# Exponentials without a bias operand, and a new plan for VectorE's share of them

## What was changed

Three things change. The exponential on ScalarE loses its bias operand and the tile `lnp` is gone; `POLY_SHIFT`, the constant that VectorE adds to its scores before it splits them into exponent and mantissa, becomes 6.207302235 instead of 6, so that VectorE's tiles carry the scale themselves. The number of chunks on VectorE stays 40, but the slots in which their products are due move (`OFF`: 20 to 16 and, in block 3, 26 to 20; the first segment of block 1 has 25), and the order of the side work around them changes. The pacing model counts VectorE's backlog into the slot at which a result is noted as ready, takes longer slots for the first 16, and lets TensorE run less far behind (`PE_LAG`).

```diff
-OFF = {1: [(8, 20), (24, 28)], 2: [(8, 20), (24, 28)], 3: [(8, 26)]}
+OFF = {1: [(8, 16), (24, 28)], 2: [(8, 16), (24, 28)], 3: [(8, 20)]}
 OFFS = [[] if k == 0 else OFF[k] for k, _, _, _ in SEGS]
+OFFS[len(SEGS) - 24] = [(8, 25), (24, 28)]
...
-POLY_SHIFT = 6
-POLY_SCALE = (1 + POLY[0] + POLY[1]) * (1 + POLY[2] + POLY[3])
+POLY_SHIFT = 6.207302235
...
+QUERIES_IN = [[], [], [], [], [0, 1, 2], [3], [4, 5], [6, 7]]
...
+        if k < LAST:
+            rest = [("Q", k + 1, c) for c in QUERIES_IN[i]] + parts[i]
+        elif i < 4:
+            rest = parts[2 * i] + parts[2 * i + 1]
+        else:
+            rest = [...][i - 4]                      # as before
         seg = len(SEGS) - 24 + p
-        o += [("E", OFF_NO[seg, j], h) for j in range(p > 0, len(OFFS[seg])) for h in range(2)]
-        o += [("Q", k + 1, i)] if k < LAST else []
...
-        o += [("E", OFF_NO[seg + 1, 0], h) for h in range(2)] if p < 23 and OFFS[seg + 1] else []
+        here = [("E", OFF_NO[seg, j], h) for j in range(p > 0, len(OFFS[seg])) for h in range(2)]
+        ahead = [("E", OFF_NO[seg + 1, 0], h) for h in range(2)] if p < 23 and OFFS[seg + 1] else []
+        late = rest[0][0] not in ("s2", "fo")
+        o += here + rest[:late] + ahead + rest[late:]
...
+FIRST_SLOT = 140
-PE_LAG = 25
+PE_LAG = 10
...
-        at[name, value] = now[0] + later
+        at[name, value] = now[0] + later + (dve_lag / SLOT if name in ("sev", "exv", "nrm", "agg") else 0)
...
+        slot = SLOT if g >= 16 else FIRST_SLOT
...
-            if pe_lag + t + switch + PIECE - SLOT > (PE_LAG if g >= 14 else 75):
+            if pe_lag + t + switch + PIECE - slot > PE_LAG:
                 break
...
-                    if n + 1 < len(USES) and USES[n + 1][0] == "op":
+                    if USES[n + 1][0] != "s2":
                         late.append(li)
...
-                sc.activation(ptu[:, g % NPT, :], sps[g % 2][:], AF.Exp, bias=lnp[:],
+                sc.activation(ptu[:, g % NPT, :], sps[g % 2][:], AF.Exp,
                               scale=0.125 / SCORE_SCALE).then_inc(ex, 1)
...
-            e.memset(lnp[:], math.log(POLY_SCALE) - POLY_SHIFT * math.log(2.0))
```

More of the change, by code:

```diff
@@ L119, in later_order @@
             parts = output_parts(k - 1)
-        seg = len(SEGS) - 24 + p
-        o += [("E", OFF_NO[seg, j], h) for j in range(p > 0, len(OFFS[seg])) for h in range(2)]
-        o += [("Q", k + 1, i)] if k < LAST else []
[L124 to L132, removed]
-        o += [("E", OFF_NO[seg + 1, 0], h) for h in range(2)] if p < 23 and OFFS[seg + 1] else []
+        if k < LAST:
[3 more added lines that the diff above has]
+        else:
+            rest = [[("op", 12, 0), ("op", 12, 1), ("op", 13, 0), ("op", 13, 1)],
+                    [("s2", 3, 0)],
+                    [("fo", t, h) for t in (12, 13) for h in range(2)],
+                    [("oq", t, h) for t in (14, 15) for h in range(2)]][i - 4]
+        seg = len(SEGS) - 24 + p
+        here = [("E", OFF_NO[seg, j], h) for j in range(p > 0, len(OFFS[seg])) for h in range(2)]
+        ahead = [("E", OFF_NO[seg + 1, 0], h) for h in range(2)] if p < 23 and OFFS[seg + 1] else []
+        late = rest[0][0] not in ("s2", "fo")
+        o += here + rest[:late] + ahead + rest[late:]
     return o + [("ot", LAST, NHP - 1)]
@@ L179, in pace @@
     now = [-2]
+    pe_lag = dve_lag = 0
     def note(name, value, later=0):
-        at[name, value] = now[0] + later
+        at[name, value] = now[0] + later + (dve_lag / SLOT if name in ("sev", "exv", "nrm", "agg") else 0)
         if name in ("trd", "otd"):
@@ L208, in force @@
         return n
-    pe_lag = dve_lag = 0
     for g in range(-2, NG + 1):
         now[0] = g
+        slot = SLOT if g >= 16 else FIRST_SLOT
         forced = 0
@@ L248, in pace @@
             switch = 0
-        pe_lag = max(0, pe_lag + t - SLOT)
-        room = SLOT + (20 if g + 1 in SEG_AT else 115)
+        pe_lag = max(0, pe_lag + t - slot)
+        room = slot + (20 if g + 1 in SEG_AT else 115)
         while head["dve"] is not None and ok(head["dve"][0], 1) and dve_lag + head["dve"][1] <= room:
@@ L254, in pace @@
             run("dve", dve, "dve")
-        dve_lag = max(0, dve_lag - SLOT)
+        dve_lag = max(0, dve_lag - slot)
     return counts, moves
@@ L339, in build_nc @@
         warm = sbuf("warm", [128, 1], F32)
-        lnp = sbuf("lnp", [128, 1], F32)
         r2t = r1t[:, 4]
```

## What the kernel has to compute

```python
r  = layernorm(x)                                   # eps 1e-5, per row of 1024
q  = einsum('bnd,hkd->bnhk', r, query_proj)         # 16 heads of 64
k  = einsum('bmd,dk->bmk', r, key_proj)             # one key and value head
v  = einsum('bmd,dv->bmv', r, value_proj)           # for all 16 query heads
p  = softmax(einsum('bnhk,bmk->bnhm', q, k) / 8)
x1 = x + einsum('bnhv,dhv->bnd', einsum('bnhm,bmv->bnhv', p, v), output_proj)
s  = einsum('btd,dm->btm', layernorm(x1), Win) + bin_        # m = 64
g  = einsum('btmh,mh->btm', relu(s[..., None] * W1 + b1), W2) + b2
out = x1 + einsum('btm,md->btd', g, Wout) + bout
```

## The kernel as it stood

| what | value |
|---|---|
| time, median of 3 runs | 1083.51 us (1082.74 to 1086.61) |
| the profiled execution's own time | 1085.42 us |
| its span on the slowest core | 1083.9 us (cores 1077.0 to 1083.9) |
| ScalarE busy | 1007.7 us, 93% |
| TensorE busy | 935.5 us, 86% |
| VectorE busy | 630.1 us, 58% |
| GpSimd busy | 74.8 us, 7% |
| chain that ended last | ScalarE 55%, TensorE 23%, issue 14%, VectorE 5% |
| mean granted TensorE clock, slowest core | 0.960 |

### Profiler output for the unedited kernel

The page is one execution under the profiler, slowest core; times in us unless marked ns, Lnnn a source line. Parts: engine busy times, 40 slices in busy tenths (PEclk is TensorE's granted clock), DMA queues, the critical chain, the costliest instruction groups (busy, mean ns, idle before and its releaser), DMA issues.

```text
span 1083.9 us, 29056 instructions; the slowest of 8 cores (1077.0 to 1083.9 us)
## 1 busy us (share of the span) xinstructions
PE 935.5 (86%) x11484; PEld 486.3 (45%) x11484; DVE 630.1 (58%) x914; ACT 1007.7 (93%) x1003; POOL 74.8 (7%) x151
## 2 busy tenths in 40 slices
PE   4799889999798899898888898897889988897785
PEld 4445555544444444444444444444444444444442
DVE  4546666523467535768875546568873377356515
ACT  2699999999999999999999999899999999999981
POOL 3212112100000000000010000000010000000000
PEclk9999999999989899999999898899999998999995
DMA  8414345400200000000130000000131001310101
GB/s 203 110 31 120 97 121 125 109 2 2 35 7 16 16 14 9 16 2 6 46 123 17 16 6 11 16 6 7 45 119 26 15 16 65 103 25 7 45 2 39
DMA packets 46290, 48.70 MB, mean 45 GB/s; under 512 B 35152, under 2 KB 35280, under 8 KB 46160
## 3 DMA queue, kind: packets, MB, share of 16 engines
q1 hardware_dynamic: 38352, 27.71, 9.6%
q0 software_dynamic: 7520, 18.62, 6.7%
q10 hardware_dynamic: 288, 0.52, 0.1%
HBM read 35.70 MB, written 8.39 MB: 41 GB/s over the span
## 4 chain that ended last, share of the span: by engine, by line
ACT 55%; PE 23%; issue 14%; DVE 5%; POOL 1%; DMA 1%; DVEq 0%; SPq 0%; POOLq 0%; ACTq 0%
ACT ptu L980 55%; PE ob L567 7%; PE spa L817 4%; PE spb L817 4%; PE sda L530 2%; PE sdb L530 2%; PE sdb L497 1%; DVE lnst L589 1%; DVE lnst L593 1%; DVE oacc L644 1%; PE sda L497 1%; POOL rstd L1003 1%; DMA xbuf<-x_own 1%; DVE xbuf L668 1%; PE ob L580 0%
## 5 line engine op out<-in xcount | busy, mean ns | idle before, releaser
L980 ACT ACTIVATE ptu<-spa,lnp 128x1024 bf16<-128x1024 f32 x492 | 602.4, 1224 | 17.3 <-PE spa L817 16.8
L980 ACT ACTIVATE ptu<-spb,lnp 128x1024 bf16<-128x1024 f32 x492 | 602.7, 1225 | 15.5 <-PE spb L817 15.0
L567 PE MATMUL ob<-vab,ptu 128*128 128x65 bf16 x7872 | 402.0, 197 | 1.2 <-ACT ptu L980 0.9
L567 PEld LDWEIGHTS ob<-vab,ptu 128*128 128x128 bf16 x7872 | 294.9, 99 | 213.2 <-issue 213.2
L817 PE MATMUL spa<-qt,k2t 64*128 64x512 bf16 x984 | 201.0, 392 | 53.3 <-ACT ptu L980 34.8
L817 PE MATMUL spb<-qt,k2t 64*128 64x512 bf16 x984 | 198.9, 391 | 50.3 <-ACT ptu L980 37.5
L817 PEld LDWEIGHTS spa<-qt,k2t 64*128 64x128 bf16 x984 | 57.9, 93 | 155.6 <-issue 151.1
L817 PEld LDWEIGHTS spb<-qt,k2t 64*128 64x128 bf16 x984 | 57.6, 93 | 150.2 <-issue 142.4
L885 DVE TENSOR_TENSOR oacc<-oacc,ob 128x520 f32<-128x520 f32 x52 | 36.2, 696 | 95.7 <-PE ob L567 95.7
L1001 POOL TENSOR_SCALAR lnve<-lnmv 128x1 f32<-128x1 f32 x48 | 18.0, 374 | 665.4 <-DVE lnmv L595 665.4
L702 DVE SCALAR_TENSOR_TENSOR r1t<-oacc 128x1024 bf16<-128x1024 f32 x40 | 49.0, 1226 | 6.8 <-DVE oacc L697 6.4
(11 more groups left out here) (135 smaller groups left out, 702.0 us busy)
## 6 DMA issues: line engine op xcount, KB each, us to landing
xbuf<-x_own SPq DMA_DIRECT2D x16, 512.0 KB, 5.7
xbuf<-x_oth SPq DMA_DIRECT2D x16, 512.0 KB, 4.3
out<-xbuf POOLq DMA_DIRECT2D x14, 512.0 KB, 3.2
xbuf<-x_own POOLq DMA_DIRECT2D x12, 512.0 KB, 7.3
wqb<-wq POOLq DMA_DIRECT2D x8, 256.0 KB, 8.0
xtra<-x_own SPq DMA_DIRECT2D x4, 512.0 KB, 6.3
xtra<-wp POOLq DMA_DIRECT2D x8, 256.0 KB, 4.5
ot<-on SPq DMA_TRANSPOSE x38, 2.3
```

What stands on the lines that cost most here:

```text
L567: r = te.matmul(osum[:, hd, c * 65:(c + 1) * 65], ptu[:, g % NPT, hd * 512 + c * 128:hd * 512 + (c + 1) * 128], vab[:, CHUNKS[s][i], :], s ...
L980: sc.activation(ptu[:, g % NPT, :], sps[g % 2][:], AF.Exp, bias=lnp[:], scale=0.125 / SCORE_SCALE).then_inc(ex, 1)
```

## On the chip

New time over old: 0.9302, so faster.

The change made the kernel faster: the ratio to the kernel before is 0.9302, 95% interval 0.9269 to 0.9336. The kernel before took 1084.7 us beside it.

A forecast was written before the change was run, and what follows sets the result against it. ScalarE was taken to set the pace through the attention loop. 1083.5 us less 97 for the bias operand, plus 18 of new waits, gave 1004 us, range 983 to 1042 us, with chance 0.93 of faster.

The forecast's parts named there:

- The main cause: ScalarE's attention loop: every exponential loses its bias operand, 975 x 0.10 us = 97 us at most off the path setting the end.
- The price of one operand: Exponentials on ScalarE: 0.10 us each for the bias operand, read against copies of the same size without bias.
- waits would give back part of it: ScalarE's waits for score matmuls, 40 to 1055 us: grow from 27 to about 45 us, giving back 18 us.
- The forecast's own way to end slower: Loop: operand fetch hidden, 1.00 us stays, earlier deadlines make scores wait behind VectorE some 10 us: 1094 us; slower had chance 0.02.
- the prediction's reason: TensorE in the loop: nearly full, 98% of 918 us, so lumps of projection work hold up scores; part of the 18 us.
- the new deadlines and pacing are worth nothing: VectorE's moved tile deadlines and the new pacing: add no work, VectorE busy 595 of 1015 us, priced at nothing.

## Looking back

### Why the prediction was right, and where its terms were off

In what follows, the plan is all of the change but the operand: the moved deadlines of VectorE's chunks, the order of the side work and the new pacing of the model.

**The main cause was the one that was forecast.** The loop is a row of 984 exponentials on ScalarE, and each one had a bias operand, a 128x1 tile. Without it two exponentials start 0.905 us apart instead of 0.997: 984 x 0.092 = 90.5 us on the path that sets the end. With the bias operand taken out of the kernel before, its scale moved into the polynomial's shift and the plan left as it was, the time fell from 1086 to 1017 us (ratio 0.9366); with it put back into the changed kernel, as a tile of zeros, the time was 1085.2 us, that of before. With a second operand read from a tile the distance rose to 1.09 us and the time to 1166.2 us. So the operand alone makes 6.3 of the 7.0 per cent.

**A better granted clock is not the cause.** The mean granted TensorE clock of the slowest core rose from 0.960 to 0.975 with the change. With the operand put back it was 0.978 and the time was that of before; with the operand alone taken away it was 0.964 and the time 1017 us.

**The Trainium skill's price agrees.** The Trainium skill, page "ScalarE: Activation LUTs", section "What ACT_TABLE_LOAD costs", gives about 93 ns for each 128x1 pointer operand. The distances here with none, one and two operands, 0.905, 0.997 and 1.09 us, differ by 92 and about 93 ns. The Trainium skill says it of the time that an instruction takes; these runs add that the price stays when the instructions follow without a gap.

**The price of one operand was read 8 ns too high.** The prediction took 0.10 us, from copies that stood 0.90 us apart and exponentials that started 1.00 to 1.01 us apart. In stretches without a wait it is 0.997 and 0.905 us. Over the loop that overstated the gain by about 7 us.

**That waits would give back part of it was right, the size was about twice too large, and the reason was only half of it.** The prediction let ScalarE's waits in the steady part grow by 18 us, from 27 to 45 us, because lumps of projection work would hold up scores. They grew by 8.5 us to 35.8 us (over the whole loop by 10.6 us, from 31.8 to 42.4). The loop closes with that: 1028.7 - 90.5 + 10.6 = 948.8 us, and 948.5 was measured. But of the 42.4 us, 17.4 stand directly behind VectorE: TensorE waited 17.0 us in six places for a chunk that VectorE had not finished, 2.2 us before. The plan brought that: with the plan and the operand put back the wait was 13.0 us, with the operand gone and the plan left as it was 2.8 us. The forecast's own way to end slower had such a wait in it, with some 10 us for the earlier deadlines; its sum had nothing for it. With the plan left as it was, the prediction's reason showed instead: 185 exponentials began 0.03 to 0.4 us late, against 83 in the changed kernel, and a lower limit on how far TensorE may run behind, changed alone, brought such short slips down from 169 to 95.

**That the new deadlines and pacing are worth nothing was wrong.** They add no work, as the prediction said, and with the operand in place they made no difference that can be measured (ratio 0.9986). Once the exponentials are faster, they are worth some 8 us (1017.2 to 1009.3 us on one chip). In the traces they shorten the loop by 962.1 - 948.5 = 13.6 us and give 3.9 us of it back at the end.

**The end got longer, which was not priced.** After the last exponential the changed kernel needs 33.4 us instead of 29.6. Its timeline there (start us, us, engine, line, operation, out<-in, shapes, count) shows what had no place in the loop any more:

```profile
974.60 1.03 PE L535 MATMUL sda<-xtra,ot 128*128 128x512 bf16 x4
...
975.46 1.46 PE L535 MATMUL sdb<-xtra,ot 128*128 128x512 bf16 x6
...
977.06 1.46 PE L535 MATMUL sda<-xtra,ot 128*128 128x512 bf16 x6
...
978.35 1.46 PE L535 MATMUL sdb<-xtra,ot 128*128 128x512 bf16 x6
```

These 22 matmuls of the output projection ran inside the loop before: there the last of their kind started at 1052.0 us, and the last exponential ended at 1054.26 us. The end was as long, 33.6 us, with the operand put back, and 29.5 us with the operand alone taken away, so it belongs to the plan.

**The sum.** Forecast: 1083.5 - 97 + 18 = 1004 us. Measured from the two traces: 1083.9 - 90.5 + 10.6 + 3.8 = 1007.8, span 1007.6 us. Three small errors, 7 us too much gain, 7 us too much given back and 4 us of the end, nearly cancel: that the forecast came within 5 us of the measured 1009 us is in part luck. The way to end slower that the prediction named, in which the operand's cost is hidden between exponentials that follow without a gap and the 1.00 us stays, fell with the measured distance of 0.905 us.

### What to carry to other kernels

When one engine runs the same instruction a thousand times without a gap, compare its start-to-start distance with that of another instruction of the same size in the trace: here a plain copy, 0.90 us apart, pointed at the 0.09 us of each exponential that were its bias operand, and a run with the operand alone taken away settled it. A constant that only rescales one of two parts can be folded into the other part. When the limiting engine is made faster, plan the others again for the new slot, because a plan that changed nothing before can then be worth something: here nothing with the slow exponentials and some 8 us with the fast ones. Measure the constants of such a plan together: with the operand gone, the limit on how far TensorE may run behind, lowered from 25 to 10 without the rest, cost 50 us (1067.9 against 1017.2 us).

### What the runs showed of the hardware that was not expected

**The recorded length of an exponential is not its cost.** In a row of exponentials without waits it grows by some 10 ns from one to the next, from 1.02 to 1.20 us, and then stays there, while the starts stay 0.905 us apart at first and about 0.92 us at 1.20. A row in the changed kernel (start us, us):

```profile
746.42 1.02 ACT L985 ACTIVATE ptu<-spa 128x1024 bf16<-128x1024 f32 x1
747.33 1.03 ACT L985 ACTIVATE ptu<-spb 128x1024 bf16<-128x1024 f32 x1
...
759.08 1.19 ACT L985 ACTIVATE ptu<-spa 128x1024 bf16<-128x1024 f32 x1
760.00 1.20 ACT L985 ACTIVATE ptu<-spb 128x1024 bf16<-128x1024 f32 x1
```

From the first to the last of these are 15 distances, (760.00 - 746.42) / 15 = 0.905 us each. So the mean length depends on how long the rows are. With the bias operand alone taken away it was 1058 ns, in the changed kernel 1131, and the second is the faster kernel. With the operand put back it was 1272 ns against 1225 before, and the two kernels took the same time (ratio 0.9986). The distance of starts is what to read.

**A late chunk can cost more than its wait.** In six places of the changed kernel TensorE waited for a chunk that VectorE had not finished. The timeline around one of them (start us, us, engine, line, operation, out<-in, shapes, count; in brackets the idle time before and what ended it):

```profile
503.91 1.20 ACT L985 ACTIVATE ptu<-spa 128x1024 bf16<-128x1024 f32 x1
...
505.87 1.22 DVE L707 SCALAR_TENSOR_TENSOR r1t<-oacc 128x1024 bf16<-128x1024 f32 x1 [0.17 <-DVE oacc L702]
...
507.24 0.60 PE L585 MATMUL ob<-vab,r1t 128*128 128x65 bf16 x8 [3.08 <-DVE r1t L707]
...
508.48 1.02 ACT L985 ACTIVATE ptu<-spb 128x1024 bf16<-128x1024 f32 x1 [3.38 <-PE spb L822]
...
510.00 1.02 ACT L985 ACTIVATE ptu<-spa 128x1024 bf16<-128x1024 f32 x1 [0.50 <-PE spa L822]
...
511.51 1.02 ACT L985 ACTIVATE ptu<-spb 128x1024 bf16<-128x1024 f32 x1 [0.48 <-PE spb L822]
...
513.01 1.02 ACT L985 ACTIVATE ptu<-spa 128x1024 bf16<-128x1024 f32 x1 [0.48 <-PE spa L822]
```

Busy time by engine in the stretches around it (PE, PEld, DVE, ACT, POOL, then granted clock, DMA share, GB/s):

```profile
496.00:504.00 8.00, 7.65 (x97) 4.06 (x96) 5.96 (x8) 8.00 (x10) 0.53 (x1) 1.00 0.32 127
504.00:509.00 5.00, 1.92 (x25) 1.12 (x21) 2.82 (x3) 1.62 (x3) 0.00 (x0) 0.71 0.00 0
509.00:513.00 4.00, 4.00 (x15) 0.74 (x15) 1.85 (x4) 2.55 (x3) 0.00 (x0) 0.51 0.15 33
513.00:521.00 8.00, 8.00 (x115) 4.44 (x114) 5.67 (x7) 7.99 (x9) 0.00 (x0) 1.00 0.01 2
```

TensorE had waited 3.08 us for VectorE. The granted clock had fallen by the time it went on, and it was 0.51, the 1.2 GHz level, until about 513 us. TensorE was busy nearly all of that time, and the exponentials were 1.5 us apart. From 503.91 to 513.01 four distances took 9.10 us; at 0.905 they would have taken 3.62. So the late chunk cost 5.5 us, of which 3.7 us came before the next exponential started and 1.8 us after.

It is not so in all six. After five of the waits (2.40, 3.08, 4.92, 3.09 and 1.36 us) the granted clock was at the lower level within 2 us of TensorE going on. After one of 2.17 us it stayed at 1.00, and the exponentials were about 0.91 us apart at once:

```profile
906.69 0.40 PE L585 MATMUL ob<-vab,r1t 128*128 128x65 bf16 x8 [2.17 <-DVE r1t L707]
...
907.51 1.02 ACT L985 ACTIVATE ptu<-spa 128x1024 bf16<-128x1024 f32 x1 [1.95 <-PE spa L822]
908.43 1.02 ACT L985 ACTIVATE ptu<-spb 128x1024 bf16<-128x1024 f32 x1
909.34 1.03 ACT L985 ACTIVATE ptu<-spa 128x1024 bf16<-128x1024 f32 x1
```

What decides it is not shown: a wait of 1.36 us was followed by the lower level and this longer one was not.
